# Moving a layer norm, the router's products and the top-2 choice into the attention program ahead of them

## What was changed

The program `norm_rows(... "n4" ...)` is gone. Its statistics, square roots, reciprocals, normalisation (now on DVE alone), turns and copies are steps inside `attention1`, each batch with its own step numbers; so are the gate products and the choice of two experts, and each batch's rows are sent to HBM as soon as they are normalised. The square roots of batches 0 to 2 are one ACT instruction at step 109, between exponentials; that of batch 3 is at step 138, with the square root's table asked for at step 131. `experts1` starts with the gap between the two best logits. The arrays `lg`, `top`, `at`, `atf`, `hit` and the HBM array move out to the caller.

```diff
+        STATE_AT, ROOT_AT = (43, 75, 107, 138), (109, 138)
+        RSTD_AT, NORMAL_AT = (111, 138), (115, 116, 117, 139)
+        TURN_AT, LOGITS_AT = (117, 119, 121, 141), (120, 122, 124, 143)
+        EARLY = (slice(0, 3 * NB), slice(3 * NB, NT))
...
-        STEPS = range(-LEAD, NU1 + 11)
+        STEPS = range(-LEAD, LOGITS_AT[-1] + 1)
...
+        def turn_x(pe, b):
+            pe.wait_ge(s_xn, b + 1)
+            slot_free(pe, "xturn", b)
+            for r in range(NB):
+                last = nc.tensor.transpose(slot("xturn", b)[:, r * P:(r + 1) * P], x_nat[:, b * NB + r, :], ident[:, :])
+            last.then_inc(s_xt, 1)
+
+        def gate_logits(pe, b):
+            slot_read(pe, "xturn", b)
+            slot_free(pe, "logits", b)
+            for r in range(NB):
+                last = nc.tensor.matmul(slot("logits", b)[:, r * E1:(r + 1) * E1], xT[:, b * T + r * P:b * T + (r + 1) * P],
+                                        gw[:, :], start=True, stop=True)
+            last.then_inc(s_lg, 1)
...
+        def state(v, b):
+            slot_read(v, "y", b)
+            norm.state(NB * (b + 1))
+            norm.aggregate(v, NB * (b + 1))
+
+        def invert(v, i):
+            v.wait_ge(s_root, i + 1)
+            nc.vector.reciprocal(norm.rstd[:, EARLY[i]], norm.std[:, EARLY[i]]).then_inc(s_rstd, 1)
+
+        def x_turned_out(v, b):
+            v.wait_ge(s_xt, b + 1)
+            nc.vector.tensor_copy(xT[:, b * T:(b + 1) * T], slot("xturn", b)[:, :]).then_inc(release("xturn", b), 1)
+
+        def normalise(v, b):
+            v.wait_ge(s_rstd, 1 + b // 3)
+            for t in range(b * NB, (b + 1) * NB):
+                last = nc.vector.tensor_scalar(x_nat[:, t, :], x_nat[:, t, :], norm.mv[:, t, 0:1], norm.rstd[:, t:t + 1],
+                                               ALU.subtract, ALU.mult)
+            last.then_inc(s_xn, 1)
+
+        def pick(v, b):
...
+            for t in range(b * NB, (b + 1) * NB):
+                last = nc.vector.max(top[:, t, :], lg[:, t, :])
+            pick_link(v, last)
+            for t in range(b * NB, (b + 1) * NB):
+                last = nc.vector.max_index(at[:, t, :], top[:, t, :], lg[:, t, :])
+            pick_link(v, last)
+            pick_link(v, nc.vector.tensor_copy(atf[:, ts, 0:TK], at[:, ts, 0:TK]))
...
+        def root(a, i):
+            norm.sems["mean_var"].wait(a, EARLY[i].stop)
+            nc.scalar.activation(norm.std[:, EARLY[i]], norm.mv[:, EARLY[i], 1], ACT.Sqrt, bias=epsc[:, 0:1]).then_inc(s_root, 1)
...
+        def rows_out(sp, b):
+            sp.wait_ge(s_xn, b + 1)
+            sp.dma_start(xd[b * T:(b + 1) * T, :].rearrange("(n p) d -> p n d", p=P),
+                         x_nat[:, b * NB:(b + 1) * NB, :]).then_inc(s_xd, 16)
...
+                    if U == NU1 + 3:
+                        nc.scalar.activation(norm.warm[:, :], epsc[:, 0:1], ACT.Sqrt)
+                    if U in ROOT_AT:
+                        root(a, ROOT_AT.index(U))
...
-                for q in range(4):
-                    sp.dma_start(xd[q * NB * P:(q + 1) * NB * P, :].rearrange("(n p) d -> p n d", p=P),
-                                 x_nat[:, q * NB:(q + 1) * NB, :]).then_inc(s_xd, 16)
                 load_experts1(sp, wgu, wd, s_w, w_gate, w_up, w_down)
...
-                v.wait_ge(s_route, LOGITS)
-                link(v, nc.vector.tensor_copy(lg[:, :, :], HT[0][:, 0, :].rearrange("p (t e) -> p t e", e=E1)))
-                choose(v)
...
-                for t in range(NT):
-                    last = nc.tensor.matmul(HT[0][:, 0, t * E1:(t + 1) * E1], xT[:, t * P:(t + 1) * P], gw[:, :],
-                                            start=True, stop=True)
-                last.then_inc(s_route, 1)
...
-        norm_rows(nc, "n4", sems, norm0, turned=xT, ident=ident)
```

More of the change, by code:

```diff
@@ L1292, with attention1 @@
 LEAD = 13
+TK = 2
 PIECES = 3
-def attention1(nc, x_nat, xT, norm, qsT, ksT, vN, inf, ident, fold, bias, Wo, bo_in, s_c):
+def attention1(nc, x_nat, xT, norm, qsT, ksT, vN, inf, ident, fold, bias, Wo, bo_in, s_c, epsc, gw, num, lg, top, at, atf, hit, xd, s_xd):
     NG1 = B * G1
@@ L1323, in attention1, with pick_link @@
         s_free = [ph.sem(f"slot{k}_free") for k in range(3)]
+        s_root, s_rstd, s_xn, s_xt, s_lg, s_pick = (ph.sem(n) for n in (
+            "root_", "rstd_", "normed_", "x_turned", "logits_", "picked"))
+        links = [0]
+        def pick_link(v, ins):
+            links[0] += 1
+            ins.then_inc(s_pick, 1)
+            v.wait_ge(s_pick, links[0])
+        STATE_AT, ROOT_AT = (43, 75, 107, 138), (109, 138)
+        RSTD_AT, NORMAL_AT = (111, 138), (115, 116, 117, 139)
+        TURN_AT, LOGITS_AT = (117, 119, 121, 141), (120, 122, 124, 143)
+        EARLY = (slice(0, 3 * NB), slice(3 * NB, NT))
         def extras(U):
@@ L1335, in extras @@
                 yield "y", (U - 41) // 32
-        STEPS = range(-LEAD, NU1 + 11)
+            if U in TURN_AT:
+                yield "xturn", TURN_AT.index(U)
+            if U in LOGITS_AT:
+                yield "logits", LOGITS_AT.index(U)
+        STEPS = range(-LEAD, LOGITS_AT[-1] + 1)
         slots = {}
@@ L1473, in add @@
             nc.vector.tensor_tensor(x, slot("y", b)[:, :], x, ALU.add).then_inc(release("y", b), 1)
+        def state(v, b):
[15 more added lines that the diff above has]
+        def pick(v, b):
+            ts = slice(b * NB, (b + 1) * NB)
+            v.wait_ge(s_lg, b + 1)
+            nc.vector.tensor_copy(lg[:, ts, :], slot("logits", b)[:, 0:NB * E1].rearrange("p (t e) -> p t e", e=E1)
+                                  ).then_inc(release("logits", b), 1)
+            slot_read(v, "logits", b)
+            for t in range(b * NB, (b + 1) * NB):
[5 more added lines that the diff above has]
+            pick_link(v, nc.vector.tensor_copy(atf[:, ts, 0:TK], at[:, ts, 0:TK]))
+            for k in range(TK):
+                wide = [P, E1, NB]
+                nc.vector.tensor_tensor(hit[:, :, k * NT + b * NB:k * NT + (b + 1) * NB], num[:, :, None].broadcast_to(wide),
+                                        atf[:, ts, k][:, None, :].broadcast_to(wide), ALU.is_equal)
         def exps(a, U):
@@ L1513, in _ @@
                                      MT[2 * h:2 * h + 2, n % 2, :].bitcast(F32)).then_inc(s_m, 16)
+                for b in range(B):
+                    rows_out(sp, b)
             @block.tensor
@@ L1535, in _ @@
                             turn_back(pe, n)
+                        elif kind == "xturn":
+                            turn_x(pe, n)
+                        elif kind == "logits":
+                            gate_logits(pe, n)
                         else:
@@ L1550, in _ @@
                                                 ALU.add).then_inc(s_xb, 1)
[L1551 to L1554, removed]
+                    if U in STATE_AT:
+                        state(v, STATE_AT.index(U))
+                    if U in RSTD_AT:
+                        invert(v, RSTD_AT.index(U))
+                    if U in NORMAL_AT:
+                        normalise(v, NORMAL_AT.index(U))
                     for kind, n in extras(U):
@@ L1560, in _ @@
                             add(v, n)
+                        elif kind == "xturn":
+                            x_turned_out(v, n)
+                        elif kind == "logits":
+                            pick(v, n)
             @block.scalar
@@ L1588, in _ @@
                 remember(g, B - 1)
-TK = 2
+    norm.stated = norm.aggregated = 0
+    for n in ("stats", "mean_var"):
+        norm.sems[n].done(NT)
 KT = TK * NT
@@ L1607, in load_experts1, with experts1 @@
         sp.dma_start(wd[0:F1 - full * P, e, full, :], w_down[e, full * P:F1]).then_inc(s_w, 16)
-def experts1(nc, x_nat, xT, gw, num, ident, grid, before, rows_of, steps_of, s_small, epsc, out, xd, yd, w_gate, w_up, w_down):
+def experts1(nc, x_nat, ident, top, hit, grid, before, rows_of, steps_of, epsc, out, xd, s_xd, yd, w_gate, w_up, w_down):
     full = F1 // P
@@ L1619, in experts1 @@
         wgu, wd = ph.sb("wgu", [P, E1, 2, F1]), ph.sb("wd", [P, E1, FT, D])
-        W = [P, NT, E1]
-        lg, top, atf = (ph.sb(n, W) for n in ("lg", "top", "atf"))
-        at = ph.sb("at", W, U32)
         gap, ratio, total, share = (ph.sb(n, [P, NT]) for n in ("gap", "ratio", "total", "share"))
         wt = ph.sb("wt", [P, TK, NT])
-        hit, seen, rank = ph.sb("hit", [P, E1, KT]), ph.sb("seen", [P, 1 + E1 * KT]), ph.sb("rank", [P, E1, KT])
+        seen, rank = ph.sb("seen", [P, 1 + E1 * KT]), ph.sb("rank", [P, E1, KT])
         unit = ph.sb("unit", [P, E1 * KT])
@@ L1649, in experts1 @@
         XT, Y = ph.ps("xturned", [P, T]), ph.ps("out", [P, T])
-        s_w, s_xd = ph.sem("weights"), ph.sem("x_out")
+        s_w = ph.sem("weights")
         s_x, s_sc, s_yr = ([ph.sem(f"{n}{k}") for k in range(c)] for n, c in (("gathered", XB), ("scattered", 2), ("y_in", B)))
@@ L1663, in total_of @@
             return banks[g // 2][:, g % 2, :]
```

(21 more changed lines are left out.)

## The program it belongs to

```python
x = _layernorm(x + attn0(x))              # 16 heads of 64
x = _layernorm(x + soft_moe(x))           # 16 experts, 64 slots each
x = _layernorm(x + attn1(x))              # 16 heads of 8, latent 32, distance bias, memory term
x = _layernorm(x + moe(x))                # below

def moe(x):                               # 2048 rows, 8 experts, F = 352, K = 2
    probs = softmax(x @ gate_w)           # [2048, 8]
    top_w, sel = top_k(probs, 2)
    top_w = top_w / top_w.sum(-1)
    y = (silu(x @ w_gate[e]) * (x @ w_up[e])) @ w_down[e]
    return sum over the two chosen e of top_w * y
```

## The kernel as it stood

| | |
|---|---|
| time, median of 3 | 925.18 us (924.23 to 926.23) |
| profiled execution's own time | 924.93 us |
| its span in the trace | 923.1 us, mean granted PE clock 0.921 |
| PE / PEld busy | 802.5 us (87%) / 553.6 us (60%) |
| DVE / ACT / POOL busy | 559.6 (61%) / 443.5 (48%) / 183.9 us (20%) |
| DMA | 29.23 MB, mean 32 GB/s |

### Its profile

How to read it: one execution, slowest core, us unless ns; L and a number is a source line. 1 busy time by engine, 2 the same in 40 slices (tenths; PEclk the granted TensorE clock), 3 DMA queues, 4 the chain that set the end, 5 groups by cost and what they waited for, 6 DMA issues and landing times. The chain is left out here.

```text
span 923.1 us, 25098 instructions
## 1 busy us (share of the span) xinstructions
PE 802.5 (87%) x10306; PEld 553.6 (60%) x10306; DVE 559.6 (61%) x1267; ACT 443.5 (48%) x864; POOL 183.9 (20%) x210
## 2 busy tenths in 40 slices
PE   6889999994699999898877999999999953699975
PEld 5668888874467777798455333433434333476755
DVE  3576666664366545786356978888887326443433
ACT  1434443442477632444357266666666751244431
POOL 1000000000054450000243000000000002577750
PEclk9899999997699999899779599999999975799998
DMA  9000000000120033000200000000000007111115
GB/s 218 9 3 4 4 4 4 4 4 2 57 59 2 1 104 102 1 2 18 51 1 6 2 3 3 2 3 4 2 4 3 2 0 234 29 48 49 47 34 137
DMA packets 40379, 29.23 MB, mean 32 GB/s; under 512 B 11146, under 2 KB 38642, under 8 KB 40046
## 3 DMA queue, kind: packets, MB, share of 16 engines
q1 hardware_dynamic: 34178, 21.37, 8.7%
q0 software_dynamic: 2496, 4.66, 1.9%
q10 hardware_dynamic: 3596, 1.63, 0.7%
HBM read 23.19 MB, written 4.65 MB: 30 GB/s over the span
## 5 line engine op out<-in xcount | busy, mean ns | idle before, releaser
L1446 DVE TENSOR_REDUCE a_negmax<-a_rowscores 128x1 f32<-128x512 f32 x256 | 163.4, 685 | 18.5 <-PE a_rowscores L1367 11.5
L1481 ACT ACTIVATE a_probs<-a_scoresT 128x1024 f32<-128x1024 f32 x128 | 131.1, 1025 | 77.9 <-PE a_scoresT L1387 77.9
L453 PE MATMUL a_proj<-xT,w_qkv 128*64 128x128 f32 x1536 | 106.9, 286 | 9.0 <-DVE a_q L552 6.5
L453 PEld LDWEIGHTS a_proj<-xT,w_qkv 128*64 128x64 f32 x1536 | 85.9, 141 | 19.1 <-DVE a_q L552 6.9
L1367 PE MATMUL a_rowscores<-ksT,qsT 24*128 24x512 f32 x256 | 82.1, 534 | 3.7 <-DVE a_negmax L1446 1.1
L1387 PE MATMUL a_scoresT<-bias,fold 96*32 96x512 bf16 x1024 | 80.9, 394 | 0.0
L1404 PE MATMUL a_outT<-a_probs,a_vz 128*32 128x256 f32 (+1 forms) x896 | 75.3, 414 | 0.3 <-ACT a_probs L1481 0.3
L1378 PE MATMUL a_scoresT<-qsT,ksT 26*128 26x512 f32 x256 | 65.7, 508 | 0.0
L585 ACT ACTIVATE a_v<-a_proj,bqkv 128x128 f32<-128x128 f32 x128 | 36.6, 372 | 52.0 <-PE a_proj L453 52.0
L604 POOL TENSOR_TENSOR a_probs<-a_probs,a_rsum 128x512 f32<-128x512 f32 x16 | 16.4, 1046 | 185.4 <-DVE a_rsum L532 185.4
L1378 PEld LDWEIGHTS a_scoresT<-qsT,ksT 26*128 26x128 f32 x256 | 24.2, 186 | 47.1 <-issue 43.4
(11 more groups left out here) (306 smaller groups left out, 1649.0 us busy)
## 6 DMA issues: line engine op xcount, KB each, us to landing
wg<-in_L_ffn_Wg_dram SPq DMA_DIRECT2D x16, 128.0 KB, 2.1
wu<-in_L_ffn_Wu_dram SPq DMA_DIRECT2D x16, 128.0 KB, 2.2
wd<-in_L_ffn_Wd_dram SPq DMA_DIRECT2D x16, 128.0 KB, 2.3
w_qkv<-in_L_attn_w_qkv_dram SPq DMA_DIRECT2D x12, 128.0 KB, 4.3
bias<-in_att_bias_dram SPq DMA_DIRECT2D x1, 1536.0 KB, 8.8
e_wgu<-in_L_ffn_w_gate_dram SPq DMA_DIRECT2D x8, 176.0 KB, 3.1
e_wgu<-in_L_ffn_w_up_dram SPq DMA_DIRECT2D x8, 176.0 KB, 3.1
x_nat<-in_L_attn_x_dram SPq DMA_DIRECT2D x4, 256.0 KB, 3.9
```

The lines of the kernel that those rows point to most:

```text
L453: last = nc.tensor.matmul(PJ[f % 2][rows[half], j, :], w[:, c, k // 3 * 4 + j, :], xT[:, t0:t0 + P], start=True, stop=True)
L1446: nc.vector.tensor_reduce(neg[:, n % 2, w // 2, h:h + 1], slot("max", i)[:, :], AX.X, ALU.max, negate=True).then_inc(release("max", i), 1)
L1481: nc.scalar.activation(PR[:, J % 3, 2 * p:2 * p + 2, :], S2[U % 2][:, :, :], ACT.Exp).then_inc(s_e, 1)
```

## Timing with the edit

Faster: a run takes 0.55% less time than it did.

| | before | changed |
|---|---|---|
| all executions, median | 924.62 us (920.51 to 926.69, n = 10) | 920.75 us (916.07 to 938.05, n = 10) |
| six of the ten | | 916.07, 916.45, 917.89, 918.99, 920.13, 921.36 us, mean PE clock 0.921 to 0.928 |
| the other four | | 932.40, 932.51, 935.97, 938.05 us, mean PE clock 0.902 to 0.907 |

The ratio is 0.9945 with a 95% interval of 0.9921 to 0.9968, so the change is faster by about half a per cent. That interval leaves the four long executions out and is taken from the six others (median 918.4 us), but the four are part of the change's story, as the experiments show; none of the ten before was longer than 926.69 us. The profiled execution is one of the four (938.05 us, span 936.2 us).

A forecast was written before the change was run, and what follows sets the result against it. PE was taken as the attention's limit (busy 137.77 of 140 us), with a serial chain across engines behind batch 3's add. The terms -12.9 + 4.2 + 0.8 = -7.9 us gave 917.3 us, range 914 to 921.

The forecast's parts named there:

- The serial stretch: From batch 3's residual add to the first routing step, 9.0 us in place of 21.9 us: 12.9 us removed.
- Three batches of turns and logits on PE: Inside the attention, PE's added turns and logits of three batches: 4.6 us, of which 4.2 us were counted as returning.
- The expert weights land just in time: At the experts' start, weights should arrive in time, as sorting from the gap on still takes about 16 us.
- The square root of batches 0 to 2 between exponentials: At step 109, ACT loads two tables of 1.28 us; with ACT slack and two score buffers, 0.8 us counted as returning.
- The counter-case: Strongest way to a slower kernel: PE stalls in the attention, then late expert weights; about 927 us, chance of slower 0.03.
- the loads stall PE in full: In the attention, the two table loads stall PE fully; with the extras in the three-bank ring, 8 us and more.
- the ring of banks: In the attention, extras in the three-bank ring stall PE at each early batch; with the table loads, 8 us and more.
- late weights: At the experts' start, weights land after the first gathered rows and hold PE back another 6 us.

## Looking back

### Why the prediction was right in sign and range, and where its steps missed

The prediction was 917.3 us (914 to 921) from 925.2 us, 7.9 us faster. Measured were 920.75 us as the median of all ten executions and 918.4 us as that of the six undisturbed ones (916.07 to 921.36 us), with a ratio of 0.9945 (0.9921 to 0.9968), about 5 us faster.

The main cause of the gain: the serial stretch from batch 3's residual add to the first routing step shrank from 22.6 to 10.1 us, because only one of four batches is normalised, turned, multiplied and chosen in it. What came back: three batches' turns and products lengthened the attention's last steps by about 4.5 us, and a square root between exponentials left PE idle for 1.9 us. Statistics moved to earlier steps gave about 1.8 us in addition. With the root one step earlier, where ACT had waits to take it up, the same change took 915.84 us, ratio 0.9916. The idle time of PE was also followed by a fall of TensorE's clock, seen in the one long execution that was profiled; the four long ones of ten took 932 to 938 us at a mean clock of 0.902 to 0.907, and the six others ran at 0.921 to 0.928.

That the total was met so closely is in part luck. The root was taken 1.2 us too cheap and the statistics' 1.8 us were not in the sum, and the two nearly cancel: -12.5 + 4.5 + 2.0 - 1.8 = -7.8 us, an estimate from the traces for an execution whose clock doesn't fall early. The six undisturbed executions gained less, 5.1 us by the ratio (3.0 to 7.3 us by its interval) or 6.2 us by the medians. None of them was profiled, so where the rest of their time lies is open. The median of all ten lies in the range since only four were long: with one more it would be near 926 us, outside it.

The marks of three traces, in us, add up to the span from the attention's first exponential on. Exponentials are named by their step, 0 to 127. "Root one step earlier" is the trace whose clock didn't fall before the last exponential.

| stretch | before | root one step earlier | changed, profiled |
|---|---|---|---|
| first exponential to step 104 | 180.28 | 179.03 | 178.95 |
| step 104 to step 112 | 14.68 | 15.36 | 16.47 |
| step 112 to the last exponential | 23.48 | 27.46 | 45.69 |
| last exponential to batch 3's add | 8.30 | 8.28 | 9.55 |
| add to the gap of the logits | 22.61 | 10.14 | 10.14 |
| gap to the first gather | 16.52 | 16.50 | 16.51 |
| first gather to the end | 133.23 | 134.34 | 134.97 |
| sum | 399.10 | 391.11 | 412.28 |

Step by step:

- *The serial stretch: 12.9 us removed.* Right: 22.61 - 10.14 = 12.47 us.
- *Three batches of turns and logits on PE: 4.2 us back.* Right within 0.3 us. The stretch from step 112 to the last exponential grew by 27.46 - 23.48 = 3.98 us, but in it the earlier statistics of batch 2 gave 0.55 us: with the statistics alone moved in the kernel before it took 22.93 us. So the turns and products cost 27.46 - 22.93 = 4.53 us. PE was the limit there, and nearly all of their own time was paid: three turns of 0.66 us and products of 1.06, 1.06 and 0.96 us, 5.1 us in sum.
- *The expert weights land just in time.* Right: from the gap to the first gather it takes 16.5 us in all traces, and from that gather to PE's first matmul 2.8 us before and changed. PE waited there for the gathered rows (5.0 us), not for weights.
- *The square root of batches 0 to 2 between exponentials, at step 109: 0.8 us, since ACT has slack and there are two score banks.* This step failed, and it is the term of the sum that was mis-sized: it measured 2.0 us. ACT's slack was read as an average (93.54 of 140 us busy), but in the steps right behind 109 ACT waits only 0.3 to 0.4 us ahead of each exponential, and a detour of 2.91 us used up what both banks held. PE waited 1.91 us, and step 104 to 112 took 16.47 us in place of the 14.49 us of the kernel with the root left out: 2.0 us. One step earlier, with 1.4 us of waiting in ACT's stream to use, the wait was 0.81 us, step 104 to 112 took 15.36 us, and the clock held.
- *The clock.* The sum had no term for it. In the profiled execution PE ran at 1.2 GHz for 41 us, from 1.1 us after that wait, and step 112 to the last exponential took 45.69 in place of 27.46 us: 18.2 us. That the detour brings it on is shown from both sides. The kernel before with nothing but the two table loads had eight of twelve executions at 929.8 to 934.6 us (unedited, it took at most 926.0 us beside them), with the halving in the one trace after a wait of 1.79 us. The change with the root one step earlier (PE's wait 0.81 us) had no long one in six, and with that root left out, so no table load there, none in five. That it is the wait, and not a table load by itself, is likely and not settled: six executions without a long one would come once in 21 times at the change's 4 in 10. Copies of 2.62 us on ACT without a table load, in the kernel before, gave a wait of 1.38 us and six of twelve executions at 928.0 to 931.4 us with a mean clock below every one of the kernel before, but the one that was profiled kept its clock.
- *A gain that wasn't seen: about 1.8 us.* The change also took the statistics of batches 0 to 2 from steps 49, 81 and 113 to 43, 75 and 107. Moved alone in the kernel before, the first exponential to step 104 took 179.04 in place of 180.28 us, and step 112 to the last exponential 22.93 in place of 23.48 us.
- *Behind the first gather.* The experts' stage took 134.34 and 134.97 us in place of 133.23 us. That is not shown to be the change's: three traces of the kernel before with an edit to the attention alone had 133.9, 134.2 and 134.3 us. What the changed kernels show and those don't is a longer wait for the read-back of the experts' rows, 8.3 to 8.6 in place of 7.6 to 7.8 us. Why that read-back is slower was not tried.

The counter-case, that the loads stall PE in full, was named, but at 8 us and more together with the ring of banks and late weights; the ring cost nothing that shows (without the root PE had no wait over 0.6 us between exponentials) and the weights were in time. What was missing in it was the clock, and that is where most of the time of the long executions went, as far as the profiled one shows.

### What to carry to other kernels

Work of several batches that waits for the last one can be worth moving ahead even into an engine that is full, if it costs less there than in the serial chain: here 12.5 us left the serial end and 4.5 us came back through a full PE. A detour on an engine that feeds PE through two banks is judged by its waits in the very steps around it, not by its mean busy share; moving it one step changed PE's wait from 1.9 to 0.8 us, and none of six executions was long. A sum of forecast terms can be met while two terms miss in opposite directions; marks at the same steps of several traces show each term by itself. When the times of a changed kernel fall in two groups and those of the kernel before do not, the granted clock by stretch shows where, and the last idle time of PE ahead of the fall is the first suspect.

### What the runs showed of the hardware

A wait of PE of 1.91 us between stretches of full work was followed by the granted clock at 0.50 for 41 us in one kernel, and with one of 1.79 us it stood at 0.50 for about 14 us in another, though PE was busy without a gap at the lower clock (16.00 of 16.00 us from 720 to 736 us in the first, 10.00 of 10.00 from 720 to 730 us in the second). Executions of the same kernel differ in this: by their times and mean clocks 4 in 10 and 8 in 12 took the long way. In the kernel whose profiled wait was 0.81 us none of six was long. What decides whether and for how long is open.

Two table loads with one root between them took 2.91 us in ACT's stream, 1.28 us each, with the next instruction starting at once. The Trainium skill, in "ScalarE: Activation LUTs", section "What ACT_TABLE_LOAD costs", gives about 1283 ns for the load and 1380 ns for a drain behind it, 2.66 us for a switch. The first number agrees with this trace, and the second doesn't appear in it: two switches by that page's figure would be about 5.3 us, an estimate, where 2.91 us were measured with the root in them, and the exponential started 0.01 us after its load had ended. The same page's advice, in the section "Table sets: the hidden batching unit", is to do all functions of one set before switching. This case agrees in part: the kernel with the root left out, which switches no table between exponentials, took 915.91 us, 2.5 us below the undisturbed executions of the change, but with both switches one step earlier, where ACT waits anyway, it was 915.84 us.
